# FFN rounding products moved between engines, features of a block stored 44 apart, the rounded tile turned by DMA

## The edit

The 704 features between the gate and down projections are stored so that the 16 features of a block lie 44 apart, by the order in which the turned gate and up weights are written; the down weights follow. VectorE, not GpSimd, scales the FFN tile and the pair's input for the rounding, and forms both products of the grid value and the block scale; the grid values, both scale parts and both products have 16 bits. GpSimd keeps the pair's product behind the rounding and the gradients. The rounded tile (12 blocks of 128 x 128, with the last columns zero) is turned by a DMA that SyncE issues, into a place of its own for each tile of the pair; TensorE's turns and ScalarE's copies of it are gone.

```diff
-        hq = ffn_v[:, :, :].bitcast(F16).rearrange("p t (q n) -> p t q n", q=2)
+        hq = sb("hq", [P, 2, 2, KC * P], F16)
...
+        ffn_s_lo = sb("ffn_s_lo", [P, 2, FBLK], F16)
...
+        def by_block(v):
+            return v.rearrange("p (k n) -> p n k", k=BLK)
+        def over_blocks(s):
+            return s.unsqueeze(1).broadcast_to([s.shape[0], BLK, s.shape[-1]])
...
+            def turn_hq(f, t):
+                sp.wait_ge(ffn_quantised, 4 * f + 2 * t + 2)
+                sp.sem_inc(hq_released, 1)
+                sp.dma_start_transpose(hqT[:, t].rearrange("p q c t -> p (q c) t"),
+                                       hq[:, t].rearrange("p q n -> p (q n)")).then_inc(hq_turned[t], 16)
...
-            def ffn_arg_of(f, t):
-                pool.wait_ge(ffn_scaled, 2 * f + t + 1)
-                times_blocks(ffn_v[:, t], gated[:, t], ffn_s[:, t, 3]).then_inc(ffn_arg, 1)
-            def ffn_value_of(f, t):
-                pool.wait_ge(ffn_rounded, 2 * f + t + 1)
-                times_blocks(hq[:, t, 0], ffn_r[:, 2], ffn_s_hi[:, t]).then_inc(ffn_quantised, 1)
-                times_blocks(hq[:, t, 1], ffn_r[:, 2], ffn_s[:, t, 4]).then_inc(ffn_quantised, 1)
...
-                    times_blocks(pair_v[:], pair_x[:], pair_s[:, 3]).then_inc(pair_arg, 1)
...
-                    turned_copy(hq_out, turn16, hq_turned, 2 * (J - 4) + 1, hq_taken)
...
-            def turn_hq(f, t):
...
                 def down(f, t, bank):
-                    pe.wait_ge(hq_taken, 2 * f + t + 1)
+                    pe.wait_ge(hq_turned[t], 16 * f + 16)
...
-                    return block_max(gated[:, t], ffn_s[:, t, 0])
+                    return block_max(by_block(gated[:, t]), ffn_s[:, t, 0])
...
+                def hidden_arg(f, t):
+                    dve.wait_ge(ffn_scaled, 2 * f + t + 1)
+                    nc.vector.tensor_tensor(ffn_v[:, t].rearrange("p (k n) -> p k n", k=BLK),
+                                            gated[:, t].rearrange("p (k n) -> p k n", k=BLK),
+                                            over_blocks(ffn_s[:, t, 3]), ALU.mult).then_inc(ffn_arg, 1)
+                def products(f, t, mark):
+                    settle(mark)
+                    q = ffn_r[:, 2].rearrange("p (k n) -> p k n", k=BLK)
+                    for part, s in enumerate((ffn_s_hi[:, t], ffn_s_lo[:, t])):
+                        nc.vector.tensor_tensor(hq[:, t, part, 0:INNER].rearrange("p (k n) -> p k n", k=BLK), q,
+                                                over_blocks(s), ALU.mult).then_inc(ffn_quantised, 1)
...
                 if prev:
+                    dve.wait_ge(pair_scaled, J - 1 + 1)
+                    nc.vector.tensor_tensor(blocks_of(pair_v[:]), blocks_of(pair_x[:]),
+                                            pair_s[:, 3].unsqueeze(2).broadcast_to([P, PBLK, BLK]), ALU.mult)\
+                        .then_inc(pair_arg, 1)
                     dve.wait_ge(pair_arg, J - 1 + 1)
```

More of the change, by code:

```diff
@@ L43 @@
 KC = 6
-CHUNKS = [c * P for c in range(KC - 1)] + [INNER - P]
-OVERLAP = KC * P - INNER
+LAST = INNER - (KC - 1) * P
 BLK = 16
@@ L81, in early_fusion_kernel @@
         neg_ident = sb("neg_ident", [P, P], F16)
-        ident16 = sb("ident16", [P, P], F16)
         half_pow = sb("half_pow", [P, 2])
@@ L116, in early_fusion_kernel @@
         ffn_v = sb("ffn_v", [P, 2, INNER])
-        hq = ffn_v[:, :, :].bitcast(F16).rearrange("p t (q n) -> p t q n", q=2)
+        hq = sb("hq", [P, 2, 2, KC * P], F16)
         ffn_r = sb("ffn_r", [P, 3, INNER], BF16)
-        ffn_s = sb("ffn_s", [P, 2, 5, FBLK])
+        ffn_s = sb("ffn_s", [P, 2, 4, FBLK])
         ffn_s_hi = sb("ffn_s_hi", [P, 2, FBLK], BF16)
+        ffn_s_lo = sb("ffn_s_lo", [P, 2, FBLK], F16)
         row_s = sb("row_s", [P, 2, 2])
         down_s = sb("down_s", [P, 2])
-        hqT = sb("hqT", [P, 2, KC, P], F16)
         res = sb("res", [P, PAIRS, 2, D])
@@ L137, in early_fusion_kernel @@
         wprod = stage[:, 3]
+        hqT = stage[:, 0:3].rearrange("p a n -> p (a n)").bitcast(F16)\
+            .rearrange("p (t q c n) -> p t q c n", t=2, q=2, c=KC)
         wbuf = w_in[:, :].rearrange("p a k n -> p (a k n)")
@@ L147, in early_fusion_kernel @@
         energy_flat = energy[:, :, :].rearrange("p a b -> p (a b)")[:, 0:S]
-        turn16 = turn[:, :, :].bitcast(F16)[:, :, 0:KC * P]
         turn_flat = turn[:, :, :].rearrange("p a b -> p (a b)")[:, 0:S]
@@ L217, in early_fusion_kernel @@
         ffn_arg = sem("ffn_arg")
-        ffn_rounded = sem("ffn_rounded")
         ffn_quantised = sem("ffn_quantised")
-        hq_turned = sem("hq_turned")
-        hq_taken = sem("hq_taken")
+        hq_released = sem("hq_released")
+        hq_turned = [sem("hq_turned_a"), sem("hq_turned_b")]
         down_ready = sem("down_ready")
@@ L270, in early_fusion_kernel, with half_of, blocks_of @@
         TURN_A = 3
+        def half_of(v, a):
+            return by_block(v)[:, a * (FBLK // 2):(a + 1) * (FBLK // 2), :]
+        def blocks_of(v):
+            return v.rearrange("p (n k) -> p n k", k=BLK)
+        def by_block(v):
+            return v.rearrange("p (k n) -> p n k", k=BLK)
+        def over_blocks(s):
+            return s.unsqueeze(1).broadcast_to([s.shape[0], BLK, s.shape[-1]])
         block = ctx.enter_context(nc.Block())
@@ L295, in load_ffn_weight @@
                              w.rearrange("(g p) k -> p g k", p=parts)).then_inc(ffn_w_loaded, 16)
+            def turn_hq(f, t):
[3 more added lines that the diff above has]
+                                       hq[:, t].rearrange("p q n -> p (q n)")).then_inc(hq_turned[t], 16)
             def slot(J, b, j, par):
+                if there(J, -4):
+                    turn_hq(J - 4, 0)
                 part = (j + 1) % PAIRS
@@ L307, in slot @@
                         .then_inc(text_loaded[part], 16)
+                if there(J, -4):
+                    turn_hq(J - 4, 1)
                 if j == 0 and has_batch(b + 2):
@@ L339, in _ @@
             nc.gpsimd.memset(half_pow[:], -0.5)
+            nc.gpsimd.memset(hq[:, :, :, INNER:KC * P], 0.0).then_inc(consts_ready, 1)
             nc.gpsimd.memset(ones[:], 1.0)
@@ L342, in _ @@
             nc.gpsimd.tensor_scalar(neg_ident[:], ident[:], -1.0, 0.0, ALU.mult, ALU.add).then_inc(consts_ready, 1)
-            nc.gpsimd.tensor_scalar(ident16[:], ident[:], 1.0, 0.0, ALU.mult, ALU.add).then_inc(consts_ready, 1)
             def times_blocks(o, a, s):
@@ L359, in weight @@
                     pool.wait_ge(w_rounded, n + 1)
-                    times_blocks(w, wr[0:parts, 0, 0:cols], s[:, 1]).then_inc(w_quantised, 1)
-            def ffn_arg_of(f, t):
-                pool.wait_ge(ffn_scaled, 2 * f + t + 1)
-                times_blocks(ffn_v[:, t], gated[:, t], ffn_s[:, t, 3]).then_inc(ffn_arg, 1)
-            def ffn_value_of(f, t):
-                pool.wait_ge(ffn_rounded, 2 * f + t + 1)
-                times_blocks(hq[:, t, 0], ffn_r[:, 2], ffn_s_hi[:, t]).then_inc(ffn_quantised, 1)
-                times_blocks(hq[:, t, 1], ffn_r[:, 2], ffn_s[:, t, 4]).then_inc(ffn_quantised, 1)
+                    if n < 2:
+                        times_blocks(w, wr[0:parts, 0, 0:cols], s[:, 1]).then_inc(w_quantised, 1)
+                    else:
+                        for m in range(KT):
+                            f = slice(m * INNER, (m + 1) * INNER)
+                            last = nc.gpsimd.tensor_tensor(
+                                by_block(w[:, f]), wr[:, 0, f].rearrange("p (n k) -> p n k", k=BLK),
+                                s[:, 1, m * FBLK:(m + 1) * FBLK].unsqueeze(2).broadcast_to([P, FBLK, BLK]), ALU.mult)
+                        last.then_inc(w_quantised, 1)
             def slot(J, b, j, par):
-                if there(J, -4):
-                    ffn_arg_of(J - 4, 1)
                 if j == 1 and has_batch(b + 1):
@@ L381, in slot @@
                         .then_inc(channel_sum, 1)
-                if there(J, -4):
-                    ffn_value_of(J - 4, 1)
                 if there(J, -1):
@@ L386, in slot @@
                     nc.gpsimd.tensor_tensor(rstd2[:], var2[:, 3], half_pow[:], ALU.pow).then_inc(ln2_rstd, 1)
-                if there(J, -1):
-                    pool.wait_ge(pair_scaled, J - 1 + 1)
-                    times_blocks(pair_v[:], pair_x[:], pair_s[:, 3]).then_inc(pair_arg, 1)
                 if there(J, 4):
@@ L410, in slot @@
                     times_blocks(pair_v[:], pair_r[:, 2], pair_s[:, 1]).then_inc(pair_quantised, 1)
-                if there(J, -3):
-                    ffn_arg_of(J - 3, 0)
                 if j == 0 and has_batch(b + 1):
@@ L425, in slot @@
                                             ALU.subtract).then_inc(grad_x, 1)
-                if there(J, -3):
-                    ffn_value_of(J - 3, 0)
             run(pool, slot, weight)
@@ L449, in weight @@
                         if n < 2:
```

(67 more changed lines are left out.)

## The computation

```python
def fp4_quant_dequant(x):                       # BLOCK = 16
    xb = x.reshape(shape[:-1] + (shape[-1] // BLOCK, BLOCK))
    scale = jnp.max(jnp.abs(xb), axis=-1, keepdims=True) / 6.0
    scale = jnp.maximum(scale, jnp.float32(1e-12))
    xn = xb / scale
    idx = jnp.searchsorted(_MID, jnp.abs(xn))
    q = _GRID[idx] * jnp.sign(xn) * scale
    return q.reshape(shape)
...
h = h + attention(_layernorm(h))                # energies, softmax, values, Wo
x = _layernorm(h)
g = silu(fp4_linear(x, w_gate)) * fp4_linear(x, w_up)   # 704 features
out = h + fp4_linear(g, w_down)
```

## The kernel as it stood

| what | value |
|---|---|
| time, median of 3 runs | 1865.27 us (1863.56 to 1868.07) |
| span of the profiled execution | 1867.3 us |
| VectorE (DVE) busy | 1631.2 us, 87% |
| TensorE (PE) busy | 1416.8 us, 76% |
| GpSimd (POOL) busy | 885.5 us, 47% |
| ScalarE (ACT) busy | 847.1 us, 45% |
| DMA queues, share of 16 engines | 8.4% |
| GpSimd, FFN scaling and two products | 133.2 + 131.9 + 133.3 us |
| TensorE, turns of the rounded tile (L678) | 81.9 us |
| ScalarE, copies of the turned tile | 137.5 us |
| VectorE's waits for other engines, 800 to 1200 us | 15.0 us |

### Profiler output for the unedited kernel

The page is one execution under the profiler, slowest core; times in us unless marked ns, Lnnn a source line. Parts: engine busy times, 40 slices in busy tenths (PEclk is TensorE's granted clock), DMA queues, the critical chain, the costliest instruction groups (busy, mean ns, idle before and its releaser), DMA issues.

```text
span 1867.3 us, 30718 instructions
## 1 busy us (share of the span) xinstructions
PE 1416.8 (76%) x10450; PEld 1023.6 (55%) x10450; DVE 1631.2 (87%) x3871; ACT 847.1 (45%) x1095; POOL 885.5 (47%) x608
## 2 busy tenths in 40 slices
PE   1236577788778788878778787878778887889975
PEld 1114355556556566556556565556556655667653
DVE  0675779999999999999999999899999999998876
ACT  0214254545536364545536354545536454555421
POOL 1443534554545554454544555455554545454433
PEclk6557789989999999989989999989999899999998
DMA  2010010101001010101001010101001010000000
GB/s 83 34 51 25 6 38 14 38 20 37 21 19 46 12 43 21 37 22 36 22 19 46 12 42 22 37 21 36 24 18 47 12 40 24 12 12 13 6 12 17
DMA packets 33093, 51.35 MB, mean 28 GB/s; under 512 B 1670, under 2 KB 16294, under 8 KB 32934
## 3 DMA queue, kind: packets, MB, share of 16 engines
q1 hardware_dynamic: 32934, 49.26, 7.9%
HBM read 36.67 MB, written 12.58 MB: 26 GB/s over the span
## 4 chain that ended last, share of the span: by engine, by line
DVE 48%; issue 25%; PE 16%; ACT 4%; POOL 4%; DMA 2%; DVEq 1%; SPq 0%; POOLq 0%; ACTq 0%
DVE ffn_s_hi L1004 8%; PE gu L542 6%; PE energy L542 5%; DVE gated L979 4%; DVE ffn_s L828 4%; PE rows L542 4%; DVE prob L966 2%; DMA img<-in_x_dram 2%; DVE stats L1120 2%; DVE xn L1030 2%; DVE yT L865 2%; POOL rstd L386 2%; DVE stats L1069 1%; DVE ffn_r L856 1%; DVE ffn_r L843 1%
## 5 line engine op out<-in xcount | busy, mean ns | idle before, releaser
L542 PE MATMUL gu<-gT,xqT 128*128 128x352 f16 x1152 | 229.6, 341 | 218.7 <-DVE gated L979 218.1
L471 ACT ACTIVATE gated<-gu,w_size 128x352 f32<-128x352 f32 x192 | 106.3, 554 | 526.8 <-PE gu L542 522.7
L348 POOL TENSOR_TENSOR ffn_v<-ffn_r,ffn_s_hi 128x704 f16<-128x704 bf16 x96 | 131.9, 1374 | 363.2 <-DVE ffn_r L860 363.2
L542 PEld LDWEIGHTS gu<-gT,xqT 128*128 128x128 f16 x1152 | 110.3, 103 | 293.9 <-DVE gated L979 236.4
L542 PE MATMUL energy<-xnT,yT 128*128 128x512 f16 (+1 forms) x1152 | 233.1, 358 | 14.6 <-issue 7.3
L542 PE MATMUL gu<-uT,xqT 128*128 128x352 f16 x1152 | 241.8, 354 | 0.0
L542 PE MATMUL rows<-vo,probT 128*128 128x256 f16 x1728 | 217.5, 283 | 9.3 <-DVE vo L865 9.3
L542 PE MATMUL rows<-dT,hqT 128*128 128x256 f16 x1728 | 208.1, 276 | 17.1 <-DVE yT L865 12.3
L542 PEld LDWEIGHTS rows<-vo,probT 128*128 128x128 f16 x1728 | 176.4, 102 | 43.9 <-DVE vo L865 10.7
L542 PEld LDWEIGHTS rows<-dT,hqT 128*128 128x128 f16 x1728 | 168.8, 99 | 47.7 <-DVE yT L865 19.2
L458 ACT CAST probT<-turn 128x768 f16<-128x768 f32 x192 | 152.9, 796 | 81.9 <-PE turn L552 75.7
(11 more groups left out here) (138 smaller groups left out, 2996.5 us busy)
## 6 DMA issues: line engine op xcount, KB each, us to landing
img<-in_x_dram SPq DMA_DIRECT2D x16, 768.0 KB
out_dram<-res SPq DMA_DIRECT2D x48, 256.0 KB, 2.1
img<-in_x_dram SPq DMA_DIRECT2D x32, 381.0 KB
h<-in_txt_dram SPq DMA_DIRECT2D x32, 256.0 KB, 2.7
w_in<-in_L_ffn_w_gate_dram SPq DMA_DIRECT2D x1, 704.0 KB
w_in<-in_L_ffn_w_up_dram SPq DMA_DIRECT2D x1, 704.0 KB
w_in<-in_L_ffn_w_down_dram SPq DMA_DIRECT2D x1, 704.0 KB
w_in<-in_L_attn_Wq_dram SPq DMA_DIRECT2D x1, 256.0 KB, 2.8
```

What stands on the lines that cost most here:

```text
L348: return nc.gpsimd.tensor_tensor(o.rearrange("p (n k) -> p n k", k=BLK), a.rearrange("p (n k) -> p n k", k=BLK), s.unsqueeze(2).broadcast_ ...
L471: nc.scalar.activation(gated[:, t, a * HALF:(a + 1) * HALF], gu[:, 0, 0:HALF], ACT.Silu, scale=w_size[:, 2, 0:1]).then_inc(silu_ready, 1)
L542: return nc.tensor.matmul(o, l, r, start=first, stop=last)
```

## A guess before measuring

VectorE, busy for 87% of the span, was taken to bound the kernel; about 195 us of added work less 144 us taken away gave 51 us more, 1915 us, with 1835 to 1985 us in 8 of 10 cases.

## On the chip

The kernel now needs 11.0% more time.

The changed kernel took 2071.05 us (2067.46 to 2075.07), the kernel before beside it 1865.8 us: a ratio of 1.110, 95% interval 1.107 to 1.113, or 205 us more.

The account below looks back on a forecast made before the run.

Parts of the forecast that it names:

- the forecast's word on the DMA turn: Turn of the rounded FFN tile: some 8 us before the first down projection needs it; expected to fit.
- VectorE's added work: On VectorE: 96 scalings 85 us, 192 two-byte products 101 us, 48 pair scalings 33 us; with overlap about 195 us in all.
- slower products: On VectorE: if the products run at one element a cycle, some 60 us come on top.
- The holds by GpSimd: VectorE's busy time that is really waiting for GpSimd: scaling holds go, 64 us plus an estimated 60 us; gradient holds stay.
- the one-element product down_s: On VectorE, held by GpSimd's scaling: 96 times the 0.67 us above some 0.15 us goes, 64 us.
- smaller delays: On VectorE, behind the other FFN products: an estimated 60 us less.
- the gradient holds of the 44-element product ffn_s_hi: On VectorE, ffn_s_hi ends with GpSimd's gradient sum; this delay was to stay, at 1.86 us a product.
- the strongest counter: With GpSimd nearly idle, ffn_s_hi falls to about 0.2 us: 159 us less, near 1757 us; anything faster had 0.28.
- ScalarE's waits: VectorE's waits for ScalarE, which loses its hqT copies: 20 us less.

## Looking back

### Why the prediction was wrong

The forecast was slower by 51 us, 1915 us, with a range of 1835 to 1985 us; measured were 2071.05 us. The direction was right; two costs were not in the sum, and the larger one decided the outcome.

**The main cause: the DMA turn shares SyncE's queue with an image load that crawls.** The step that failed is the forecast's word on the DMA turn: it saw some 8 us for the turn before the first down projection needs the tile, a figure that stands in none of the rows it names, and expected the turn to fit. By itself it does: it lands 3.7 us after its issue at the median, and in a slot without the load the down projection starts 6.3 us after the issue (1040.41 to 1046.69) without a wait. What the forecast left out is the queue in front of the turn: once per batch two loads of neighbour rows of a later image, 127 partitions each, crawl at 23 to 25 GB/s, the output store behind them takes 12.74 us to issue, and the next turn is issued 10.5 us after its tile is ready (1003.15 - 992.67). VectorE waited for the down projection 14 times, 114.7 us in all, against 7.8 us in the kernel before. With those loads cut into 112 and 15 partitions the changed kernel took 1926.78 us and the kernel before 1835.38 us, so the change costs 91 us and not 205: 114 us go with the crawl. With the turn alone given back to TensorE and ScalarE, and the crawl left, the changed kernel took 1946.88 us, 124 us less.

The Trainium skill, "DMA: Bandwidth & Descriptors", "Why a DMA increments its semaphore by 16 and not by 1", says that a copy is spread over the largest number of DMA engines, up to 16, that divides the slowest dimension of both its sides, and that 127 partitions give one. The trace agrees as far as it goes: 23 to 25 GB/s with 127 partitions, and 6.1 us to landing for 336 KB in 112 partitions; it does not show which DMA engine moved what.

**The second: the block maxima over features 44 apart.** The sum had no term for them; the number of elements read is the same. They went from 886 to 1449 ns, 54 us over 96 tiles. With the maxima over neighbours in memory, which are not those of the blocks and so show the price alone, they were 886 ns again; this gained 45 us where the image load no longer crawled, and only 23 us where it did, because the wait for the turn grew by 24.6 us. The Trainium skill, "SBUF — State Buffer", "Door 1: The DMA port swizzle", says that SBUF is read in lines of 16 bytes and that an access that crosses to a new line pays. The trace agrees: each float32 read lies 176 bytes from the last here (44 x 4), and (1449 - 886) / 704 is 0.8 ns an element more.

**VectorE's added work: right.** The prices taken from neighbours' rows, 85 + 101 + 33 = 219 us, met 84.8 us for the scalings, 99.6 us for the products and 33.5 us for the pairs, 217.9 us. The 60 us that the forecast held ready for slower products did not come.

**The holds by GpSimd: more ended than forecast, and not where it said.** The forecast took 64 us off the one-element product down_s, which lost 68.4 us, and an estimated 60 us off smaller delays, of which some 36 us came (17.8 us in the statistics' variance, 14.8 us in the second scale part, 9.2 us in two others, less 5.5 us gained in one). It said that the gradient holds of the 44-element product ffn_s_hi would stay, and named as the strongest counter that they would end, worth 159 us. Neither came. ffn_s_hi fell from 1658 to 246 ns, 135.6 us; but the gradient instructions run on, and about half of what they held moved: the first small product after the block maxima rose by 69.9 us (391 to 1118 ns), and one of the held ones ends with GpSimd's vdiff. In the same way the pair's second rounding step lost 75.1 us and its first gained 74.7 us. Why the other half of ffn_s_hi's hold ended is not shown. Summed over groups, VectorE's busy time is 113 us up: 218 of new work, 54 of the stride, 10 of weight turns written 44 apart, and 169 of holds off, where the forecast had 124. Neighbours overlap, so the engine's own busy time is 96 us up.

The Trainium skill, "SBUF — State Buffer", "Who interferes with whom", names the port pair that VectorE and GpSimd share as the one place where engines contend, as an exclusive lock. The trace agrees in the times: the held product ended at 1032.09 and vdiff at 1032.04; which port either used it does not show.

**ScalarE's waits: right once the crawl is gone.** The forecast took 20 us off. In the changed kernel the idle time before the gating product fell by 6.7 us (51.5 to 44.8); with the loads cut into 112 and 15 partitions on both sides it fell by 19.5 us (55.5 to 36.0).

The sum of it: 114 us to the crawl and 45 us to the stride. The 46 us left come near the 51 us that the forecast had for everything, and this is partly luck: some 40 us more of holds ended than the forecast's 124, and about as much came that it did not have. About 18 us of that are the gate and up weights, turned once in the first 200 us, by VectorE's busy and idle time there; no run took them off. Moving the products back to GpSimd in the new layout did not recover the 46 us (1891.93 against 1881.36 us). How the rest splits between new work and ended holds in the old layout was not tried.

### What to carry to other kernels

Before work goes to a DMA, read the queue that will issue it: a load that nobody waits for can crawl at no cost until something urgent stands behind it, and then it costs time in every round, here some 8 us a batch. A stall in an instruction's row that ends with another engine's instruction can move when the held instruction is shortened or moved: of the 136 us that left ffn_s_hi here, 70 us stood in another row afterwards. A new layout has to be priced at every reader and writer, not only at the ones that it helps.

### What was not expected of the hardware

Loads of 127 partitions ran at 23 to 25 GB/s, and issuing the second of them held SyncE's queue for 14.6 us and the store after it for 12.7 us; cut into 112 and 15 partitions they landed in 6.1 to 7.1 us at the median, which was worth 1.5% in the kernel before (1835.38 against 1863.45 us). A DMA turn of a 128 x 1536 tile of 16-bit values landed in 3.7 us. GpSimd's float32 scaling of 128 x 704 took 1674 ns where the scale changes from element to element, in the layout 44 apart, against 1385 ns where one scale holds for 16 neighbours; its product behind the pair's rounding, which is the same in these two runs, took 1147 ns in both. After 10.40 us of idle time TensorE ran a down projection in 4.02 us at a granted clock of 0.50, against 2.13 us at 1.00.
